# Nibble unpacking of weight tiles 2 to 7: one slot ahead, its scaling on ScalarE, in a kernel of four mixer layers and a dequantised matmul

## The edit

Tiles 0 and 1 are handled as before. For tiles 2 to 7 VectorE takes the nibbles apart in slot w instead of w + 1, behind the statistics of the input tile; ScalarE does the multiply and add of the scale at the end of slot w, before `weight_out`; GpSimd's sum stays in slot w + 1 and waits for a new semaphore. The packed nibbles are now loaded before the sparse tile and have a semaphore of their own.

```diff
--- before.py
+++ after.py
@@ -330,6 +330,8 @@
         x_first_loaded = [sem(f"x_first_loaded{i}") for i in range(TILES_PER_CHUNK)]
         xr_loaded = [sem(f"xr_loaded{i}") for i in range(4)]
         w_loaded = [sem(f"w_loaded{i}") for i in range(2)]
+        nibbles_loaded = [sem(f"nibbles_loaded{i}") for i in range(2)]
+        deq_ahead_ready = sem("deq_ahead_ready")
         stored = [sem(f"stored{i}") for i in range(4)]
 
         ident_zeroed, ident_ready = sem("ident_zeroed"), sem("ident_ready")
@@ -413,8 +415,8 @@
 
             def load_weight(t):
                 if t < OT:
+                    sp.dma_start(nibbles_in[t % 2], packed[t * P:(t + 1) * P, :]).then_inc(nibbles_loaded[t % 2], 16)
                     sp.dma_start(w_nat[t % 2], ortho[t * P:(t + 1) * P, :]).then_inc(w_loaded[t % 2], 16)
-                    sp.dma_start(nibbles_in[t % 2], packed[t * P:(t + 1) * P, :]).then_inc(w_loaded[t % 2], 16)
 
             def load_middle(t):
                 if 0 <= t < TILES:
@@ -506,8 +508,11 @@
 
             def add_ortho(w):
 
-                pool.wait_ge(deq_ready, w + 1)
-                pool.wait_ge(w_loaded[w % 2], 32 * (w // 2 + 1))
+                if w < 2:
+                    pool.wait_ge(deq_ready, w + 1)
+                else:
+                    pool.wait_ge(deq_ahead_ready, w - 1)
+                pool.wait_ge(w_loaded[w % 2], 16 * (w // 2 + 1))
                 nc.gpsimd.tensor_tensor(w_nat[w % 2], w_deq[w % 2], w_nat[w % 2], ALU.add).then_inc(w_ready, 1)
 
             power_steps = [0]
@@ -739,6 +744,14 @@
                         act.wait_ge(filled[bw], kw + 1)
                     nc.scalar.activation(x_hi[:, mid % 2, u * KH:(u + 1) * KH, :].rearrange("p k t -> p (k t)"),
                                          bank[b][:, :], ACT.Copy).then_inc(x_hi_ready, 1)
+
+            def dequantise(w):
+                if w == 2:
+                    act.wait_ge(tables_shared, 1)
+                act.wait_ge(offsets_ready, 2 * (w + 1))
+                nc.scalar.activation(w_deq[w % 2], offsets[w % 2].rearrange("p i two -> p (i two)"), ACT.Identity,
+                                     bias=minus_8_scales[:, w:w + 1],
+                                     scale=col("scales", w)).then_inc(deq_ahead_ready, 1)
 
             def weight_out(w):
 
@@ -860,6 +873,8 @@
                     front_both(f)
                 if mid is not None and n > MID:
                     middle_out(mid)
+                if n > 1 and weight_of(n + 1) is not None:
+                    dequantise(weight_of(n + 1))
                 if w is not None:
                     weight_out(w)
                 if g is not None:
@@ -1060,7 +1075,7 @@
 
             def unpack(w):
 
-                dve.wait_ge(w_loaded[w % 2], 32 * (w // 2 + 1))
+                dve.wait_ge(nibbles_loaded[w % 2], 16 * (w // 2 + 1))
                 nib = nibbles_in[w % 2]
                 off = offsets[w % 2]
                 if w > 1:
@@ -1068,6 +1083,8 @@
                 vv.tensor_scalar(off[:, :, 0], nib, 15, None, ALU.bitwise_and).then_inc(offsets_ready, 1)
                 vv.tensor_scalar(off[:, :, 1], nib, 4, 15, ALU.logical_shift_right,
                                  ALU.bitwise_and).then_inc(offsets_ready, 1)
+                if w >= 2:
+                    return
                 if w == 0:
                     dve.wait_ge(tables_shared, 1)
                 dve.wait_ge(offsets_ready, 2 * (w + 1))
@@ -1203,7 +1220,7 @@
                 if before is not None:
                     residual("back", 1, before)
                 if filling(n):
-                    if w is not None and w > 0:
+                    if w == 1:
                         unpack(w)
                     before = weight_of(n - 1)
                     if before is not None and mid is None:
@@ -1212,6 +1229,8 @@
                         front_stats(fronts_of(1)[1])
                     for f in fr[:1]:
                         front_stats(f)
+                if weight_of(n + 1) is not None:
+                    unpack(weight_of(n + 1))
                 before = final_of(n - 1)
                 if before is not None:
                     b, k = TURN["final features", before]
```

## The program it belongs to

```python
def _dequant(base_packed, scales):
    low = base_packed & 15
    high = base_packed >> 4 & 15
    offs = jnp.stack([low, high], axis=-1).reshape(base_packed.shape[0], -1)
    return (offs.astype(jnp.float32) - 8.0) * scales

w = _dequant(base_packed, scales) + ALPHA * w_ortho      # 1024 x 1024, ALPHA = 1
x = x + _L0_attn_ref(_layernorm(x), ...)                 # four mixer + MLP layers
x = x + jnp.einsum('bsi,oi->bso', _layernorm(x), w)
```

## The kernel as it stood

| | |
|---|---|
| median of 3 runs | 859.26 us (858.43 to 859.5) |
| the profiled execution: time, span | 859.1 us, 857.3 us |
| TensorE, VectorE, ScalarE, GpSimd busy | 96%, 78%, 57%, 44% |
| chain that ended last, by engine | PE 80%, DVE 7%, POOL 4%, ACT 4%, issue 4% |

### Profiler output for the unedited kernel

One profiled execution on the slowest core, in us unless ns is written; L12 is line 12 of the kernel. 1 busy time (PEld: TensorE's weight loads), 2 busy tenths in 40 slices (PEclk: granted clock), 3 DMA queues, 4 the chain that ended last, 5 costly groups with the idle time before them and its releaser, 6 DMA issues.

```text
span 857.3 us, 12552 instructions
## 1 busy us (share of the span) xinstructions
PE 821.1 (96%) x4058; PEld 644.1 (75%) x4058; DVE 669.2 (78%) x1357; ACT 487.2 (57%) x867; POOL 376.3 (44%) x534
## 2 busy tenths in 40 slices
PE   5789898998999999999999999999999999999998
PEld 5756555666778787877888788877777777888886
DVE  6888899899697989888797978777888886544441
ACT  6567776776566666675566655566555555311211
POOL 5888896655344444354444444232222223221210
PEclk9989999999999999999999999999999999999999
DMA  9312221320222202221222201111111111122121
GB/s 329 140 50 92 69 87 61 111 86 14 75 75 75 73 25 75 74 75 50 74 75 74 74 1 50 50 50 50 49 50 50 50 50 50 66 82 99 50 74 49
DMA packets 18709, 61.12 MB, mean 71 GB/s; under 512 B 1939, under 2 KB 3030, under 8 KB 18646
## 3 DMA queue, kind: packets, MB, share of 16 engines
q1 hardware_dynamic: 18596, 60.32, 20.1%
q10 hardware_dynamic: 50, 0.01, 0.0%
HBM read 43.55 MB, written 16.78 MB: 70 GB/s over the span
## 4 chain that ended last, share of the span: by engine, by line
PE 80%; DVE 7%; POOL 4%; ACT 4%; issue 4%; DMA 0%; POOLq 0%; DVEq 0%; ACTq 0%
PE bank L1310 15%; PE bank L1312 15%; PE bank L1311 15%; PE bank L1304 5%; PE bank L1377 3%; PE bank L1286 3%; PE bank L1489 3%; PE bank L1297 3%; PE bank L1530 3%; PE bank L1483 3%; PE bank L1484 3%; PE bank L1527 2%; PE bank L1528 2%; PE bank L1534 2%; ACT normed L647 2%
## 5 line engine op out<-in xcount | busy, mean ns | idle before, releaser
L1310 PE MATMUL bank<-w_hi,x_hi 128*128 128x512 f32 x508 | 210.8, 415 | 0.0
L1312 PE MATMUL bank<-w_hi,x_lo 128*128 128x512 f32 x508 | 201.2, 396 | 0.0
L1311 PE MATMUL bank<-w_lo,x_hi 128*128 128x512 f32 x508 | 200.6, 395 | 0.0
L488 POOL TENSOR_TENSOR rstd<-var,minus_half 128x4 f32<-128x4 f32 x72 | 78.0, 1083 | 161.3 <-DVE var L998 158.9
L1006 DVE TENSOR_TENSOR xr<-bank,xr 128x512 f32<-128x512 f32 x128 | 86.3, 689 | 76.5 <-PE bank L1312 76.5
L471 POOL TENSOR_TENSOR rstd_w<-var_w,minus_half 128x1 f32<-128x1 f32 x64 | 50.5, 790 | 203.2 <-DVE var_w L981 202.6
L647 ACT ACTIVATE normed<-bank,shift,rstd 128x128 f32<-128x128 f32 x288 | 107.6, 466 | 14.3 <-POOL shift L491 13.7
L1312 PEld LDWEIGHTS bank<-w_hi,x_lo 128*128 128x128 f32 x508 | 95.7, 188 | 23.3
L638 ACT ACTIVATE xhat<-xr,shift_w,rstd_w 128x1024 f32<-128x1024 f32 x32 | 39.8, 1244 | 127.5 <-POOL shift_w L475 127.5
L1311 PEld LDWEIGHTS bank<-w_lo,x_hi 128*128 128x128 f32 x508 | 96.0, 189 | 18.5
L1310 PEld LDWEIGHTS bank<-w_hi,x_hi 128*128 128x128 f32 x508 | 95.7, 188 | 18.3
(11 more groups left out here) (153 smaller groups left out, 1615.9 us busy)
## 6 DMA issues: line engine op xcount, KB each, us to landing
xr<-in_L_attn_x_dram SPq DMA_DIRECT2D x32, 512.0 KB, 4.1
out_dram<-xr SPq DMA_DIRECT2D x32, 512.0 KB, 2.9
xin<-in_L_attn_x_dram SPq DMA_DIRECT2D x24, 512.0 KB, 3.2
x_first<-in_L_attn_x_dram SPq DMA_DIRECT2D x8, 512.0 KB, 6.1
xr<-in_L_ffn_w_ortho_dram SPq DMA_DIRECT2D x8, 512.0 KB, 3.5
xr<-n_L_ffn_base_packed_dram SPq DMA_DIRECT2D x8, 256.0 KB, 4.0
W_nat<-in_L_attn_W_dram SPq DMA_DIRECT2D x1, 1024.0 KB, 9.2
z<-in_L_attn_Win_dram SPq DMA_DIRECT2D x1, 512.0 KB, 7.6
```

Source lines behind the costliest of these rows:

```text
L488: nc.gpsimd.tensor_tensor(rstd[:, i, :], var[:, i, :], minus_half[:, :], ALU.pow).then_inc(rstd_ready[i], 1)
L1310: mm(ps, hi, w_h, start=first, stop=False)
L1311: mm(ps, hi, w_l, start=False, stop=False)
L1312: return mm(ps, lo, w_h, start=False, stop=last)
```

## Expected

The chain of waits from statistics through root and normalising to `yn_lo` bounds slots 2 to 8, mostly not VectorE; TensorE limits from slot 10. Terms 4 x 0.25 + 0.4 - 0.2 = 1.2 us less: 858.0 us, between 856.0 and 859.9.

## Timing with the edit

The kernel needs nearly the same time, 0.22% less.

The changed kernel takes 857.08 us (median of 13 runs, 855.66 to 858.93) beside 859.26 us of the kernel before (13 runs): a ratio of 0.9978, 95% interval 0.997 to 0.9985. The profiled execution took 857.08 us, with a span of 855.2 us. Measured a second time, the same kernel gave 857.44 us beside 858.76 us of the kernel before, a ratio of 0.9989 (0.9979 to 0.9998). So it is faster by something between 1 and 2 us; the two intervals overlap only narrowly.

A forecast was written before the change was run, and what follows sets the result against it.

The forecast's parts named there:

- The main cause: Root on the chain, 1.30 us in slot 5 beside unpacking: moving the nibble instructions away saves about 0.35 us.
- The price of the move: Moved instructions meet GpSimd's 2.36 us sum, losing part of 0.35 us: 0.25 us counted in slots 3, 5, 6, 7.
- The way to a slower kernel: Unpacking and GpSimd's sum hold each other up, `yn_lo` 0.4 us late in six slots: about 861.5 us; slower, chance 0.08.
- Slot 4 waits for TensorE and gives nothing: Slot 4: TensorE is what it waits for, so the move gains nothing there.
- Slot 8: All three unpacking instructions vanish from VectorE and `yn_lo` starts without a wait: 0.4 us gained.
- Slot 2: 0.2 us lost: Slot 2 unpacks two tiles with no slack: 0.2 us lost.
- The sum of 1.2 us: Whole kernel: 4 x 0.25 + 0.4 - 0.2 = 1.2 us less, giving 858.0 us.
- the shift carries to the end: From slot 10 TensorE limits, so the time gained earlier should reach the kernel's end whole.
- ScalarE took the scaling free: Tightest slot: ScalarE's 1.25 us of scaling fits into 1.40 us idle, at no cost.
- the scaling on its own bought VectorE almost nothing: Slots 2 to 8: the 0.81 us of scaling leaving VectorE buy nothing by themselves, except in slot 8.

## Review

### Why the prediction was right, and where it was not

The forecast was 858.0 us, 1.2 us less than before, between 856.0 and 859.9; 857.08 us were measured at first (2.2 us less) and a ratio of 0.9989 the second time (about 1 us less). The time and the main mechanism hold; the terms of three slots do not.

**The main cause, as forecast.** In the kernel before, VectorE's nibble instructions (int32, 512 elements, 0.42 us each) ran right behind the token statistics, while GpSimd ended the root (the 128x4 instruction that gives the reciprocal root of the variance) that all of the slot waits for. They held the root at 1.30 us and the shift behind it at 0.27 us in slots 3, 5, 6, 7 and 8 of the profile. Moved behind the statistics of the input tile, they leave 1.04 and 0.20 us, and from the root's start to `yn_lo` the time falls from 6.02 to 5.69 us. This is shown both ways. The same two instructions added to the changed kernel at the old place brought 1.30 us, 6.01 us and a ratio of 1.0015, while two statistics instructions of the same length there left 1.04 us and 0.9981. And in the kernel before, leaving out the scaling alone gave 0.9997, leaving out the nibbles too 0.9969, with each of slots 3 to 8 another 0.30 to 0.34 us shorter. The changed order of the loads is not the cause: the last of these kernels has the old order and the gain.

By the Trainium skill, SBUF — State Buffer, section "SBUF: two separate sides", VectorE and GpSimd share a pair of ports that is "an exclusive lock, not a bandwidth split", which a VectorE instruction takes in a two-port mode or, against a GpSimd instruction that reads SBUF, with two SBUF inputs; whichever starts first has it for the whole instruction. The runs agree in kind: a nibble instruction holds the root's end, a statistics instruction doesn't, and GpSimd's sum held the moved nibble instruction to 1.42 us. They don't agree with a lock for the whole instruction where the root is concerned: a nibble instruction ran in its usual 0.42 us inside the root's 1.30 us.

**The price of the move, forecast and a little smaller.** The moved instructions do meet GpSimd's 2.35 us sum. I took 0.1 us a slot off for it, counting 0.25 us for each of slots 3, 5, 6 and 7. The first of them takes 1.42 us instead of 0.42 us, but `yn_lo` waits for ScalarE about as long. It costs less than I took off: slots 3, 5 and 6 give 0.27, 0.27 and 0.34 us, and slot 7 gives 0.34 between executions at full clock (15.14 us with the scaling left out of the kernel before, 14.80 in the changed kernel). The way to a slower kernel that I had feared, `yn_lo` 0.4 us late in six slots, did not come; its 861.5 us can be added up (859.26 + 6 x 0.4 + 0.2 - 0.4) only with the 0.4 us of slot 8 still taken off, which the forecast did not say.

**"Slot 4 waits for TensorE and gives nothing": this step failed.** That wait was the low clock of one execution. Windows of the kernel before (the stretch, its length, busy us of PE, PEld, DVE, ACT and POOL, the granted clock, DMA share, GB/s):

```profile
97.00:99.00 2.00, 0.66 (x4) 0.42 (x4) 2.00 (x5) 0.41 (x1) 0.40 (x2) 1.00 0.03 8
...
101.00:102.00 1.00, 1.00 (x6) 1.00 (x6) 0.93 (x6) 0.72 (x2) 0.92 (x3) 0.50 0.00 0
```

and of the changed kernel:

```profile
97.00:99.00 2.00, 0.67 (x5) 0.44 (x5) 2.00 (x5) 1.37 (x2) 0.28 (x2) 1.00 0.04 8
...
101.00:102.00 1.00, 1.00 (x11) 1.00 (x10) 1.00 (x3) 0.97 (x4) 1.00 (x2) 1.00 0.39 84
```

After an equally idle stretch TensorE ran at 0.50 (1.2 GHz) in one and at full clock (2.4 GHz) in the other. With the clock full slot 4 took 15.91 us in the kernel before without its scaling, and takes 15.69 us changed: if the scaling was worth nothing there, as in slots 3, 5 and 6, it gives 0.22 us, a little less than the others. The other 0.6 us of the 0.83 us between the two profiles are the clock's. GpSimd and VectorE in slot 4 of the kernel before:

```profile
100.00 1.04 POOL L488 TENSOR_TENSOR rstd<-var,minus_half 128x4 f32<-128x4 f32 x1 [2.61 <-DVE var L998]
...
101.30 1.54 POOL L488 TENSOR_TENSOR rstd<-var,minus_half 128x4 f32<-128x4 f32 x1
...
101.19 0.43 DVE L1068 TENSOR_SCALAR deq_odd<-xr 128x512 int32<-128x512 int32 x1
```

Under the low clock the second of the slot's two sets of statistics came late, so the nibble instructions began after the first root had ended and left it at 1.04 us; it was the slot's second root, 1.54 us instead of 1.01 us, that met the unpacking. At full clock (the kernel without the scaling) this slot's root took 1.30 us like the others.

**Slot 8 was mis-sized.** The forecast gave it 0.4 us, because there the whole unpacking vanishes from VectorE and `yn_lo` had started without a wait; it gives 0.69 us. The scaling's leaving gives 0.37 us there, near the 0.4 us forecast (15.90 to 15.53 us with the scaling alone left out), but I did not add the shorter root, another 0.32 us (15.53 to 15.21 us).

**"Slot 2: 0.2 us lost" failed in size and perhaps in kind.** Slot 2 now takes two tiles apart, and `yn_lo` comes 0.67 us later after the root. In the first profile this cost nothing (17.86 us against 17.87): TensorE waits 0.78 us before the matmul on `yn_lo`, but no longer 0.59 us before the sixteen projection matmuls behind it, which start 8.20 us after the root as before. In the second profile the slot took 19.89 us, with the granted clock at 0.54 over the stretch of these projection matmuls: 2.0 us, nearly as much as all the rest gains. A low clock lay on them in four of the five traces that take tile 2 apart in slot 2 (slots of 19.32 to 21.35 us) and in none of the three that don't (17.86 or 17.87 us). That would fit the narrower gain of the second measurement, and the 0.9969 of the kernel without unpacking, whose slots 3 to 8 are only 0.2 us shorter than those of the changed kernel (94.43 against 94.63 us in its second profile). But eight traces are few, and the later `yn_lo` did not start all of these low spells: in the second profile of the changed kernel the clock had fallen by 69.88 us, before TensorE came to the matmul on `yn_lo`. No run moved tile 2 alone. Whether the move brings the low clock about stays open.

**The sum.** With every slot at full clock, slots 3 to 8 give about 0.27 + 0.22 + 0.27 + 0.34 + 0.34 + 0.69 = 2.1 us, not the 1.4 us counted; slot 2 gave back nothing in one profile and 2.0 us in the other, not 0.2. The sum of 1.2 us lies between the two measured gains, and that it does is partly luck: slots 4 and 8 were given too little and slot 2, in one profile of two, far too small a loss. From slot 9 on the shift carries to the end nearly whole, as forecast: slot 9 began 2.25 us earlier, and the span was 2.1 us shorter.

**What was right to leave out.** ScalarE took the scaling free, even in the tightest slot: 1.23 us where 1.40 us were idle, 0.26 us left. And the scaling on its own bought VectorE almost nothing; its leaving only makes room: with the scaling put back behind the moved nibble instructions the root stayed at 1.04 us, but `yn_lo` came 6.26 us after it, and the kernel took 861.14 us, a ratio of 1.0031 to the kernel before.

### What to carry to other kernels

Where a short GpSimd instruction lies on the chain, look at what VectorE runs at its end: an instruction that is off the chain itself can lengthen one that is on it, and moving it pays where its new place has room. Compare the same GpSimd instructions in stretches with and without that neighbour: here the difference was 0.33 us (1.30 + 0.27 against 1.04 + 0.20), and leaving the neighbour out shortened each slot by 0.30 to 0.34 us. Before calling an engine the limit of a stretch, look at its granted clock there: one low spell of one execution looks like a structural wait.

### What the runs showed of the hardware that I had not expected

- A low clock costs by what lies under it. Slot 7 took 16.20 us at a mean granted clock of 0.89 and 15.14 us at 1.00, in kernels with the root at 1.30 us; slot 3 took 17.51 us at 1.00 and 17.54 us at 0.90 in two executions of the changed kernel.
- The end of GpSimd's small instruction, not its whole run, collides with VectorE: the nibble instruction inside the root kept its 0.42 us, and the root ended 0.04 us behind it (117.82 and 117.78 us in slot 5). The scaling does the same: in slot 4 of the kernel before the second root took 1.54 us instead of 1.01 us and ended 0.04 us behind VectorE's 0.81 us scaling (102.84 and 102.80 us).
